# State space: the two output products of a batch spread over eight 32x32 tiles of the matmul array

### Which function is being tuned?

```python
dt = jnp.exp(log_dt)
dA = jnp.exp(-jnp.exp(log_A) * dt[:, None])
dB = B_param * dt[:, None]
def step(h, u):
    h = dA * h + dB * u[..., None]
    y = jnp.einsum('dn,bdn->bd', C_param, h) + D_param * u
    return (h, y)
```

### What was edited?

In groups 2 and 3 the feature whose states stand on the 32 rows of place q now has its output on the 32 PSUM rows of place (q + 1) mod 4. `across` visits one group of either kind in turn, so that eight successive matmuls name eight different 32x32 tiles, where they named four tiles twice before. For its groups 2 and 3, `within` computes the 128 output columns and the 64 end-state columns of a feature in two matmuls, because they go to different rows; that makes 24 calls for each batch in place of 16, with the same number of columns in all. The order of the features in the parameter arrays is changed on the host to suit.

```diff
--- before.py
+++ after.py
@@ -274,28 +274,41 @@
                 t.wait_ge(s_bt, b + 1)
                 if b >= 2:
                     t.wait_ge(s_y, b - 1)
+
                 for g in range(4):
+                    o = (g // 2) * 512 + (g % 2) * 192
                     for q in range(4):
-                        ch = 4 * g + q
-                        o = (g // 2) * 512 + (g % 2) * 192
-                        chunks = bass.AP(U, b * 16 + ch, [[32768, 128], [1024, 32]])
-                        ins = t.matmul(PY[b % 2][32 * q:32 * q + 32, o:o + 192], chunks,
-                                       MB[b % 2][:, ch * 192:ch * 192 + 192], start=g % 2 == 0, stop=False,
-                                       tile_position=(0, 32 * q), skip_group_check=True)
+                        p = (q + g // 2) % 4
+                        chunks = bass.AP(U, b * 16 + 4 * g + p, [[32768, 128], [1024, 32]])
+                        m = (4 * g + q) * 192
+                        ins = t.matmul(PY[b % 2][32 * p:32 * p + 32, o:o + (192 if p == q else 128)], chunks,
+                                       MB[b % 2][:, m:m + (192 if p == q else 128)],
+                                       start=g % 2 == 0, stop=False,
+                                       tile_position=(0, 32 * p), skip_group_check=True)
+                    for q in range(4):
+                        p = (q + g // 2) % 4
+                        if p != q:
+                            chunks = bass.AP(U, b * 16 + 4 * g + p, [[32768, 128], [1024, 32]])
+                            m = (4 * g + q) * 192
+                            ins = t.matmul(PY[b % 2][32 * q:32 * q + 32, o + 128:o + 192], chunks,
+                                           MB[b % 2][:, m + 128:m + 192], start=False, stop=False,
+                                           tile_position=(0, 32 * q), skip_group_check=True)
                 ins.then_inc(t_it, 1)
 
             def across(b):
                 t.wait_ge(v_sc, b + 1)
-                for g in range(4):
+                for ge in range(2):
                     for nh in range(2):
-                        k = 2 * g + nh
-                        o = (g // 2) * 512 + (g % 2) * 192
-                        for q in range(4):
-                            r = slice(32 * q, 32 * q + 32)
-                            ins = t.matmul(PY[b % 2][r, o:o + 128],
-                                           HB[b % 2][r, 7 + k * 32:39 + k * 32],
-                                           GP[b % 4][r, k * 128:k * 128 + 128], start=False, stop=False,
-                                           tile_position=(32 * q, 32 * q), skip_group_check=True)
+                        for g in (ge, ge + 2):
+                            k = 2 * g + nh
+                            o = (g // 2) * 512 + (g % 2) * 192
+                            for q in range(4):
+                                r = slice(32 * q, 32 * q + 32)
+                                p = (q + g // 2) % 4
+                                ins = t.matmul(PY[b % 2][32 * p:32 * p + 32, o:o + 128],
+                                               HB[b % 2][r, 7 + k * 32:39 + k * 32],
+                                               GP[b % 4][r, k * 128:k * 128 + 128], start=False, stop=False,
+                                               tile_position=(32 * q, 32 * p), skip_group_check=True)
                 ins.then_inc(t_in, 1)
 
             t.wait_ge(v_gw, 1)
@@ -1309,9 +1322,15 @@
     return np.ascontiguousarray(a.reshape(NT, 128, D)[:, ::-1, :]).reshape(TOK, D)
 
 
+def _by_slots(a):
+
+    order = [4 * g + (q + g // 2) % 4 for g in range(4) for q in range(4)]
+    return a.reshape(64, 16, 64)[:, order].reshape(1024, 64)
+
+
 def _by_quads(a):
 
-    return np.ascontiguousarray(a.reshape(256, 4, 2, 32).transpose(1, 3, 0, 2).reshape(128, 512))
+    return np.ascontiguousarray(_by_slots(a).reshape(256, 4, 2, 32).transpose(1, 3, 0, 2).reshape(128, 512))
 
 
 def _expert_rows(i):
@@ -1350,7 +1369,7 @@
     base = {
         "p1a": _by_quads(i["L0_attn_log_A"]), "p1t": _by_quads(dt),
         "p1b": _by_quads(i["L0_attn_B_param"]), "p1c": _by_quads(i["L0_attn_C_param"]),
-        "p2a": i["L0_attn_log_A"].reshape(128, 512), "p2t": dt.reshape(128, 512),
+        "p2a": _by_slots(i["L0_attn_log_A"]).reshape(128, 512), "p2t": _by_slots(dt).reshape(128, 512),
         "wot": np.ascontiguousarray(i["L0_attn_W_out"].T), "gw": i["L0_ffn_gate_w"],
         "wc1": wc1, "wc2": wc2,
         "ws1": i["L0_ffn_ws1"], "ws2": i["L0_ffn_ws2"], "ws3": i["L0_ffn_ws3"],
```

### Where does the old version spend its time?

The page is one execution under the profiler, slowest core; times in us unless marked ns, Lnnn a source line. Parts: engine busy times, 40 slices in busy tenths (PEclk is TensorE's granted clock), DMA queues, the critical chain, the costliest instruction groups (busy, mean ns, idle before and its releaser), DMA issues.

```text
span 2604.8 us, 38336 instructions; the slowest of 8 cores (2583.8 to 2604.8 us)
## 1 busy us (share of the span) xinstructions
PE 2330.4 (89%) x15444; PEld 1235.4 (47%) x15444; DVE 705.5 (27%) x1161; ACT 493.9 (19%) x799; POOL 589.9 (23%) x376
## 2 busy tenths in 40 slices
PE   0058999958998899999995999999999999999999
PEld 0047888844444344444442444444444444444444
DVE  2876766633233320000000111111111111111142
ACT  6535665522111100000000111111111111111000
POOL 1056777626444003200000000000000000000120
PEclk9999999979999999999997999999999999999999
DMA  9023444366655517401064437146225326235982
GB/s 304 1 68 104 117 119 109 111 198 241 208 198 198 202 49 240 179 8 57 0 250 169 160 122 308 56 185 251 107 103 209 114 87 235 83 121 216 309 291 94
DMA packets 129375, 402.71 MB, mean 155 GB/s; under 512 B 20752, under 2 KB 61280, under 8 KB 124592
## 3 DMA queue, kind: packets, MB, share of 16 engines
q1 hardware_dynamic: 103216, 231.51, 26.8%
q0 software_dynamic: 25984, 168.74, 17.6%
HBM read 512.11 MB, written 108.27 MB: 238 GB/s over the span
## 4 chain that ended last, share of the span: by engine, by line
PE 80%; DMA 5%; issue 4%; ACT 4%; DVE 3%; POOL 2%; SPq 1%; DVEq 0%; ACTq 0%; POOLq 0%
PE ps L453 25%; PE py L438 12%; PE ps L347 8%; PE ps L385 6%; PE ps L387 6%; PE py L408 5%; PE ps L267 2%; PE py L295 2%; PE py L498 2%; PE ps L481 2%; PE ps L483 2%; PE py L282 2%; PE py L246 2%; POOL E L1025 2%; PE ps L246 2%
## 5 line engine op out<-in xcount | busy, mean ns | idle before, releaser
L267 PE MATMUL ps<-GP,E 32*128 32x128 f32 x4096 | 140.2, 282 | 140.9 <-POOL GP L1041 119.2
L453 PE MATMUL ps<-X1a,XTE 128*128 128x512 f32 x512 | 223.8, 595 | 0.2 <-ACT XTE L626 0.2
L453 PE MATMUL ps<-X1b,XTE 128*128 128x512 f32 x512 | 222.4, 592 | 0.0
L347 PE MATMUL ps<-WOT,YG 128*128 128x512 f32 x512 | 222.2, 592 | 0.0
L453 PE MATMUL ps<-X1c,XTE 128*128 128x512 f32 x480 | 208.5, 592 | 0.0
L744 DVE TENSOR_TENSOR MB<-ps,MK 128x512 f32<-128x512 f32 x256 | 177.9, 765 | 94.9 <-PE ps L267 94.7
L267 PEld LDWEIGHTS ps<-GP,E 32*128 32x128 f32 x4096 | 126.4, 191 | 155.6 <-issue 155.6
L385 PE MATMUL ps<-XT,WS 128*128 128x512 f32 x384 | 196.1, 592 | 0.0
L387 PE MATMUL ps<-XT,WS 128*128 128x512 f32 x384 | 196.1, 592 | 0.0
L1041 POOL TENSOR_TENSOR GP<-E,CB 128x1024 f32<-128x1024 f32 x64 | 146.2, 2285 | 104.3 <-ACT E L531 82.4
L1025 POOL TENSOR_TENSOR E<-LA,IO 128x1056 f32<-128x1056 f32 x64 | 133.1, 2079 | 142.9 <-DVE LA L703 127.9
(11 more groups left out here) (236 smaller groups left out, 2540.9 us busy)
## 6 DMA issues: line engine op xcount, KB each, us to landing
LAB<-lad SPq DMA_DIRECT2D x64, 512.0 KB, 4.6
xsd<-ZB SPq DMA_DIRECT2D x47, 512.0 KB, 4.9
XS<-xsd SPq DMA_DIRECT2D x47, 512.0 KB, 4.6
ysd<-YB SPq DMA_DIRECT2D x47, 512.0 KB, 2.9
U<-xo SPq DMA_DIRECT2D x16, 512.0 KB, 19.7
U<-xg SPq DMA_DIRECT2D x16, 512.0 KB, 18.0
ytd<-YST SPq DMA_DIRECT2D x256, 32.0 KB, 1.9
YG<-ytd SPq DMA_DIRECT2D x4, 2048.0 KB, 10.7
```

What stands on the lines that cost most here:

```text
L267: ins = t.matmul(PS[q][:, g * 128:g * 128 + 128], past, GP[b % 4][r, k * 128:k * 128 + 128], start=nh == 0, stop=nh == 1, tile_position=(3 ...
L347: ins = t.matmul(PS[2 * (ti % 2) + h][:, :], YG[tt % 2][:, dcc * 512 + k * 128:dcc * 512 + k * 128 + 128], WOT[:, dcc * 1024 + h * 512:dcc ...
L453: ins = t.matmul(PS[2 + h][:, :], XTE[:, c * 128:(c + 1) * 128], X1[s % 3][:, o:o + 512], start=c == 0, stop=c == 7, skip_group_check=True)
```

### What were the times without the change?

| what | us |
|---|---|
| time, median of 3 runs (2606.41 to 2611.02) | 2609.84 |
| the profiled execution: its time | 2606.38 |
| its span on the slowest core (the cores: 2583.8 to 2604.8) | 2604.8 |
| TensorE busy in matmuls, over the span | 2330.4 (89%) |
| `kernels` L267 busy / `within` L282 / `across` L295 | 140.2 / 108.7 / 128.1 |
| GpSimd L1041 (GP) / L1025 (exponents) busy | 146.2 / 133.1 |
| start of `kernels(1)`, the second of the 64 | 163.07 |
| start of `kernels(63)`, the last | 537.64 |

### Faster or slower?

Run time went up by 1.2%.

The kernel after the change takes 2637.88 us (median of 4 runs, 2634.1 to 2643.67), beside 2608.12 us before (4 runs, 2605.1 to 2611.02). The ratio is 1.0116, with a 95% interval of 1.0092 to 1.0140: 30 us slower.

The account below looks back on a forecast made before the run. GpSimd's 5.73 us round was taken to bound the state space, just above TensorE's 5.5 us. Across would save up to 0.84 us a batch, but only 8 us of at most 19 would reach the end: 2602 us, range 2592 to 2613.

Parts of the forecast that it names:

- the eight tiles: In across, 64 matmuls issue over 1.68 us on four tiles; eight would halve that, up to 0.84 us a batch off TensorE.
- where the limit was: In the state space, GpSimd's 5.73 us loop is already slower than TensorE's 5.5 us; a faster TensorE only waits.
- Within keeps its columns: In within, 16 more matmul and weight load pairs cost 0.1 to 0.2 us a batch; TensorE's round falls to about 4.8 us.
- recovers in a few batches: After stalls in the state space, TensorE with 0.7 us to spare catches up, holding GpSimd up less; 8 us gained.
- the stalls themselves stay: Stalls such as 1.98 us inside one kernels call remain, so under half of the possible 19 us is gained.
- The way to the other side that was named: Pair issue limits across, staying 1.95 us; within gains up to 0.4 us, TensorE's round 5.9 us, about 2622 us; slower 0.14.

### Why was the prediction wrong?

The prediction was 2602 us, faster; measured were 2637.88 us, 1.0116 times before. The main cause is the split of eight of within's calls in two, 16 more pairs of weight load and matmul a batch. With it alone, and across as before, the kernel took 2634.79 us, ratio 1.0103 (1.0078 to 1.0129). With the eight-tile across alone it took 1.0010 times before (0.9995 to 1.0025).

**Right: the eight tiles.** It was said that the issue of across would halve, by 0.84 us a batch. It went from 1.68 to 0.88 us, and across from 1.95 to 1.15 us.

**Right in kind: where the limit was.** It was said that GpSimd's round of 5.73 us already bounds the batch and that a faster TensorE wins little. With the fast across alone nothing was won. What the sum left out is the round of `kernels` and the masks on VectorE, each of which waits for the other: 5.2 us before and 5.8 us after.

**Wrong: "Within keeps its columns but gets 16 more matmul and weight load pairs; I allow 0.1 to 0.2 us a batch for them."** As time of TensorE this was close: within went from 1.62 to 1.85 us, 0.23 us. The step that failed was to charge the pairs to TensorE alone and to leave GpSimd's round at 5.73 us. While within runs, it slows VectorE, ScalarE and GpSimd, and the new one does so about twice as much. I fitted, over the 8 cores, each mask's time above the shortest masks against the time for which it met kernels, within and across; it loses about 0.25 us per us of within before and 0.55 us after, and next to nothing by the other two. Without a fit: masks that lay wholly in within took 0.90 us before and 1.22 us after, those that met none of it 0.69 and 0.70 us. The masks of MB (VectorE) went from 0.77 to 0.94 us, the entries of MB that ScalarE makes from 1.32 to 1.69, and on GpSimd GP from 2.30 to 2.66 and the exponents from 2.06 to 2.23. GpSimd's round became 6.27 us, 33 us more over the 62 batches from the second kernels call to the last, a stage that went from 363.4 to 398.3 us.

The cause of that is in the reading of the weights. They are 32 values of U that lie 4096 bytes apart, and the new within loads 24 such sets by 48 loads in place of 16 by 32. With neighbouring values in their place, and nothing else changed, the masks took 0.68 us, the entries 1.15 and GP 2.04. The loads themselves were slower too: 24 took 1.00 us, and from neighbouring places 0.81 us. Why the loss for each us of within doubled, with half as many loads again, was not tested. The Trainium skill, on the page "Advanced Engine Details and Errata", section "SBUF Cachelines", says that there is a penalty when each access falls in another cacheline; the trace agrees. On the page "SBUF — State Buffer", section "Who interferes with whom", the Trainium skill says that "PE and ACT never wait on anyone". Here the measurement differs and decides: ScalarE's entries took 1.15 us with near weights, and 1.69 us with far ones.

**Wrong: after stalls TensorE "recovers in a few batches", and "the stalls themselves stay".** The stalls do not stay, they grow as TensorE gets faster, because they are its waits for instructions. Before the change 12 of 14 on one core end at, or two after, the same count in every 256 instructions (boundary stalls, from here on), 1.4 us after a 16 KB block of instructions has landed, and blocks came about every 4.5 us (3.9 to 5.0 us over all the kernels tried). Before the change TensorE wanted 326 instructions a batch in about 5.5 us, about what came; it had hardly any spare time to recover with. Across over eight tiles alone raised these stalls from 13 to 26 us to 36 to 51 us on three cores, and the stage got no shorter. The change also raised the count to 358. With neighbouring weights, so that no engine was slowed, the changed kernel still took 2631 to 2638 us, and its boundary stalls came to 66 to 74 us. With half of `kernels` left out, 64 instructions a batch fewer, it took 2589.26 us; that run took 0.9 us of work a batch away as well, and its boundary stalls stayed at 59 to 79 us, so it does not show the count of instructions to be the cause. With all instructions kept, and the load of ScalarE's input LAB cut from 512 to 64 KB a batch beside the neighbouring weights, it took 2575 to 2579 us, the blocks came every 3.9 us and the boundary stalls fell to 28 to 40 us. On the page "Runtime: NRT & Kernel Launch", section "Instruction fetch mechanics", the Trainium skill says that instructions come in blocks of 16 KiB, 256 of them, which the trace bears out (8 packets more for 2,048 instructions more), and that crossing to the next is mostly hidden. In this stage it is not.

**The way to the other side that was named** (eight tiles run no faster than four) had the issue of pairs as TensorE's limit, with across still at 1.95 us and 2622 us. Its mechanism fell with across's 1.15 us. That the added pairs would make the kernel slower was right, but by the slowing of the other engines and by the rate at which blocks of instructions land, not by the rate at which TensorE issues pairs. Against this way the measured time is 16 us longer still.

**Why 30 us and not more.** Slowed engines and late instructions, the two losses, do not add up. With mainly the slowed engines left (LAB cut to 64 KB, weights 4096 bytes apart) the stage took 381.4 us, with the supply alone (LAB whole, neighbouring weights) 392.0, with both 398.3, with LAB cut and neighbouring weights 336.9. Each hides behind the other. How much of the 398.3 us is to be put down to which is not a number that these runs can give.

### What carries over to other kernels?

An instruction that adds no columns is not free: it costs a place in the supply of instructions and one more read of its weights. In a stage of many small matmuls, count TensorE's instructions a round against the rate at which they have come (here 256 in 3.9 to 5.0 us), before making them faster. Look at how far apart the values of a weight operand lie, since loads from far places slowed the three engines that worked beside them; what a gather of them would cost was not tried, and in the kernel before neighbouring weights alone changed nothing (ratio 0.9993). When one limit is taken away and the time stays, look for the second before calling the first harmless: here neither of two cures gave over 17 us, and both together gave 61.

### What did the runs show of the hardware?

- TensorE's weight loads of 32 values 4096 bytes apart slowed ScalarE, VectorE and GpSimd together. ScalarE's instruction of 128x1024 took 1.15 us with neighbouring weights beside it and up to 2.20 us on the mean with far ones.
- TensorE stood still at every 256th instruction when its block was late, and went on 1.4 us (median) after the block had landed. One such stall was 2.65 us long. No block was in reserve: at all 993 such stalls over 1 us, in eight kernels, just one packet of 16,384 bytes had landed for each boundary passed.
- Eight 32x32 tiles ran nearly twice as fast as four (26 ns each): 64 weight loads and matmuls of 128 columns were issued over 0.88 us, 14 ns each.
- What else delays the blocks is open. With the load of LAB cut from 512 to 64 KB a batch they still came only every 3.9 us, with 34 us of stalls on core 2. Only the traffic of LAB was tried.
